# Local output projection of a gated cross-attention layer: four f32 products a tile replaced by twelve f32r products of high and low parts

### What is the reference?

```python
def local_attn(x, Wqkv, Wout):              # x: 4 x 1024 x 256, windows of 64, 8 heads of 64
    qkv = x @ Wqkv.T
    q, k, v = jnp.split(qkv, 3, axis=-1)
    q, k, v = map(towin, (q, k, v))
    ke, ve = (expand(k), expand(v))         # each window with its two neighbours
    sim = jnp.einsum('bhnid,bhnjd->bhnij', q, ke) * SCALE
    attn = jax.nn.softmax(jnp.where(valid, sim, -1000000000.0), axis=-1)
    o = jnp.einsum('bhnij,bhnjd->bhnid', attn, ve)
    o = o.transpose(0, 2, 3, 1, 4).reshape(b, n, H * DH)
    return o @ Wout.T                       # 512 -> 256, the local output projection

x = x + jnp.tanh(g_xattn[0]) * cross_attention(_layernorm(x), ctx_768, ...)
x = x + jnp.tanh(g_ffn[0]) * (routed(_layernorm(x)) + local_attn(_ln(_layernorm(x)), Wqkv, Wout_l))
```

### Which lines change?

The result of `bank_v` is copied by ScalarE as before, but into an f32r tile `OThi`; VectorE subtracts it from the bank into `OTlo`. The weights are split once into `Wohi` (ScalarE) and `Wolo` (GpSimd). TensorE makes twelve products: four of high by high, four of high by low weights, and four of low by high weights, and waits for `OTlo` ahead of the last four only. VectorE subtracts at the top of its iteration t for tile t-3; for the last tile of a row it does so among the splitting of the next row's input. The wait for the weights moves from TensorE to ScalarE, and four small tiles are allocated earlier.

```diff
--- before.py
+++ after.py
@@ -724,7 +724,9 @@
         V = s.sb("V", [P, TB, IN])
         VS = s.sb("VS", [P, TB, HP, DH])
         WoT = s.sb("WoT", [P, HP, C])
-        OT = s.sb("OT", [P, HP * P])
+        k["gam"], k["nk"], k["NK"], k["NV"] = s.sb("gam", [P, CC]), s.sb("nk", [P, HP]), s.sb("NK", [P, HP * H]), s.sb("NV", [H, IN])
+        OThi, OTlo = s.sb("OThi", [P, HP * P], F32R), s.sb("OTlo", [P, HP * P], F32R)
+        Wohi, Wolo = s.sb("Wohi", [P, HP, C], F32R), s.sb("Wolo", [P, HP, C], F32R)
         outb = s.sb("outb", [P, 2, C])
         null, ones, masked, SM, Z, one, part4 = li.null, li.ones, li.masked, li.SM, li.Z, li.one, li.part4
         blocks, fold, rows, bits, ranks, token = li.blocks, li.fold, li.rows, li.bits, li.ranks, li.token
@@ -760,7 +762,6 @@
         E = s.sb("E", [P, 3, H, 3 * W])
         hot = s.sb("hot", [P, 2, TB, P], F16)
         pT, pTe = s.sb("wpT", [P, H, P]), s.sb("wpTe", [P, HP, P])
-        k["gam"], k["nk"], k["NK"], k["NV"] = s.sb("gam", [P, CC]), s.sb("nk", [P, HP]), s.sb("NK", [P, HP * H]), s.sb("NV", [H, IN])
         bank_v, bank_o = ps[6], ps[7]
 
         w_loaded, routing_step, s_copied = s.sem("w_loaded3"), s.sem("routing_step"), s.sem("s_copied")
@@ -772,6 +773,7 @@
         recip_made, probs_made = s.sem("w_recip"), s.sem("w_probs")
         p_turned, pT_made, pTe_made = s.sem("w_p_turned"), s.sem("w_pT"), s.sem("w_pTe")
         pv_done, oT_made = s.sem("w_pv"), s.sem("w_oT")
+        oTlo_made, wohi_made, wolo_made = s.sem("w_oTlo"), s.sem("wohi_made"), s.sem("wolo_made")
         projected, z_made, out_made = s.sem("w_projected"), s.sem("z_made"), s.sem("out_made")
         k["scale_step"], k["zeroed"], k["null_loaded"], k["hw_loaded"] = scale_step, zeroed, null_loaded, hw_loaded
         k["z_made"], k["z_stored"], k["out_stored"] = z_made, z_stored, out_stored
@@ -834,6 +836,9 @@
             pool.wait_ge(k["cross_pv"], NT)
             pool.memset(k["NK"][:], 0.0).then_inc(zeroed, 1)
             pool.memset(k["NV"][:], 0.0).then_inc(zeroed, 1)
+
+            pool.wait_ge(wohi_made, 1)
+            pool.tensor_tensor(flat(Wolo[:]), flat(WoT[:]), flat(Wohi[:]).bitcast(F32), ALU.subtract).then_inc(wolo_made, 1)
 
             def gather(g, pair):
 
@@ -931,6 +936,9 @@
                         log_sum(1)
                     if first and n == 8:
                         renew(1)
+                    if first and n == GH - 1:
+                        act.wait_ge(w_loaded, 16)
+                        act.activation(flat(Wohi[:]), flat(WoT[:]), ACT.Copy).then_inc(wohi_made, 1)
                 for t in range(TB + 2):
                     u = t - 2
                     if u >= 0:
@@ -954,7 +962,7 @@
                             li.high(act, b + 1, m)
                     if u >= 0:
                         act.wait_ge(pv_done, b * TB + u + 1)
-                        act.activation(OT[:], bank_v[:], ACT.Copy).then_inc(oT_made, 1)
+                        act.activation(OThi[:], bank_v[:], ACT.Copy).then_inc(oT_made, 1)
                     if ahead:
                         li.high(act, b + 1, 3)
                     if stage == "descend" and t % (TB // 2) == TB // 2 - 1 and t < TB:
@@ -1112,6 +1120,11 @@
                     for j in range(2):
                         to, of = slice(W * j, W * (j + 1)), slice(W * (1 - j), W * (2 - j))
                         dve.tensor_copy(VS[to, t], V[of, t].rearrange("p (x j n) -> p x j n", j=2, n=DH)[:, :, j]).then_inc(vs_made, 1)
+
+            def low_values(i):
+
+                dve.wait_ge(oT_made, i + 1)
+                dve.tensor_tensor(OTlo[:], bank_v[:], OThi[:].bitcast(F32), ALU.subtract).then_inc(oTlo_made, 1)
 
             def batch_row(b, stage, first=False, last=False):
 
@@ -1158,6 +1171,8 @@
                     index_queries()
                 for t in range(TB + 3):
                     v = t - 3
+                    if 0 <= v < TB - 1 or last and v == TB - 1:
+                        low_values(b * TB + v)
                     renewed_here = stage == "descend" and t == HB
                     if stage == "descend" and t < TB and not renewed_here:
                         if t == 0:
@@ -1207,6 +1222,7 @@
                         li.low(dve, b + 1, 1)
                         li.scale_shift(dve, b + 1, 3)
                         li.low(dve, b + 1, 2)
+                        low_values(b * TB + TB - 1)
                         li.low(dve, b + 1, 3)
                     if stage == "descend" and t < TB:
                         next_sum(update_slot(b, t, 2))
@@ -1372,7 +1388,6 @@
 
                 pe.wait_ge(ylo_made, b * TB + TB)
                 if first:
-                    pe.wait_ge(w_loaded, 16)
                     pe.wait_ge(sum_kept, 1)
                 for t in range(TB + 3):
                     u, v = t - 2, t - 3
@@ -1411,6 +1426,8 @@
                     if v >= 0:
                         i = b * TB + v
                         pe.wait_ge(oT_made, i + 1)
+                        if v == 0:
+                            pe.wait_ge(wolo_made, 1)
                         if v >= 1:
                             pe.wait_ge(z_made, i)
 
@@ -1420,8 +1437,11 @@
                             pe.wait_ge(idx_made, 2)
                         if stage == "bisect" and t == TB:
                             pe.wait_ge(bit_step, 3 * TB * 2 + 3)
-                        for p in range(HP):
-                            ins = pe.matmul(bank_o[:, 0:C], OT[:, P * p:P * (p + 1)], WoT[:, p], start=(p == 0), stop=(p == HP - 1))
+                        products = [(o, w, p) for o, w in ((OThi, Wohi), (OThi, Wolo), (OTlo, Wohi)) for p in range(HP)]
+                        for n, (o, w, p) in enumerate(products):
+                            if n == 2 * HP:
+                                pe.wait_ge(oTlo_made, i + 1)
+                            ins = pe.matmul(bank_o[:, 0:C], o[:, P * p:P * (p + 1)], w[:, p], start=(n == 0), stop=(n == len(products) - 1))
                         ins.then_inc(projected, 1)
                     if ahead:
                         li.turn(pe, b + 1, 2)
```

### What does the profiler show before the change?

How to read it: one execution, slowest core, us unless ns; L and a number is a source line. 1 busy time by engine, 2 the same in 40 slices (tenths; PEclk the granted TensorE clock), 3 DMA queues, 4 the chain that set the end, 5 groups by cost and what they waited for, 6 DMA issues and landing times.

```text
span 850.2 us, 19933 instructions
## 1 busy us (share of the span) xinstructions
PE 819.9 (96%) x7374; PEld 711.6 (84%) x7374; DVE 519.6 (61%) x1498; ACT 518.9 (61%) x2088; POOL 258.4 (30%) x225
## 2 busy tenths in 40 slices
PE   7999999999999999899999999999999999998995
PEld 5789989998999899778888888888888777886774
DVE  1568876766667677853655356555776747735553
ACT  2588758776885798366764566645664366623331
POOL 1133304331422345103351124301543036643000
PEclk8999999999999999999999999999999999999998
DMA  9710100100000010200011001100011004210000
GB/s 256 251 50 27 39 27 13 37 31 20 25 27 35 14 35 29 75 2 2 27 33 44 1 2 33 45 25 2 8 39 45 14 15 155 64 56 14 7 7 12
DMA packets 31687, 34.93 MB, mean 41 GB/s; under 512 B 4144, under 2 KB 29808, under 8 KB 31600
## 3 DMA queue, kind: packets, MB, share of 16 engines
q1 hardware_dynamic: 29920, 30.80, 11.2%
q0 software_dynamic: 960, 2.62, 1.0%
q10 hardware_dynamic: 720, 0.39, 0.2%
HBM read 16.50 MB, written 13.11 MB: 35 GB/s over the span
## 4 chain that ended last, share of the span: by engine, by line
PE 83%; DVE 9%; ACT 5%; issue 1%; DMA 1%; POOL 0%; SPq 0%
PE psum L1310 15%; PE psum L686 13%; PE psum L650 11%; PE psum L1424 6%; PE psum L1445 4%; PE psum L1344 4%; PE psum L631 4%; PE psum L1455 3%; PE psum L1401 3%; PE psum L582 2%; PE psum L1351 2%; ACT cross_probs L399 2%; PE psum L1700 2%; PE psum L598 2%; PE psum L666 1%; PE psum L1432 1%
## 5 line engine op out<-in xcount | busy, mean ns | idle before, releaser
L399 ACT ACTIVATE cross_probs<-psum,cross_mx 128x77 f32<-128x77 f32 x512 | 160.7, 382 | 39.0 <-DVE cross_mx L481 38.8
L862 POOL TENSOR_TENSOR window_E<-window_E,window_wrc 128x768 f32<-128x768 f32 x64 | 93.6, 1474 | 226.8 <-DVE window_wrc L1223 226.4
L322 POOL TENSOR_TENSOR cross_probs<-cross_probs,cross_rc 128x1232 f32<-128x1232 f32 x32 | 72.1, 2252 | 207.2 <-DVE cross_rc L554 207.2
L399 ACT ACTIVATION_READ_ACCUMULATOR cross_probs<-psum,cross_mx 128x1 f32 x512 | 129.9, 264 | 0.0
L916 ACT ACTIVATE window_E<-psum,window_wmx 128x192 f32<-128x192 f32 x256 | 103.7, 437 | 23.4 <-DVE window_wmx L1172 23.3
L686 PE MATMUL psum<-cross_Uhi,cross_pThi 128*128 128x256 f32 x320 | 93.2, 291 | 2.9 <-DVE cross_pTlo L489 2.8
L686 PE MATMUL psum<-cross_Uhi,cross_pTlo 128*128 128x256 f32 x320 | 90.5, 283 | 0.0
L686 PE MATMUL psum<-cross_Ulo,cross_pThi 128*128 128x256 f32 x320 | 90.5, 283 | 0.0
L686 PEld LDWEIGHTS psum<-cross_Uhi,cross_pThi 128*128 128x128 f32 x320 | 61.1, 191 | 4.7 <-issue 2.9
L1172 DVE TENSOR_REDUCE window_wmx<-psum 128x4 f32<-128x768 f32 x64 | 58.2, 950 | 9.2 <-PE psum L1351 8.5
L1424 PE MATMUL psum<-window_WoT,window_OT 128*128 128x256 f32 x256 | 62.0, 385 | 1.0 <-ACT window_OT L957 1.0
(11 more groups left out here) (250 smaller groups left out, 1952.5 us busy)
## 6 DMA issues: line engine op xcount, KB each, us to landing
all_XR<-x SPq DMA_DIRECT2D x4, 1024.0 KB, 13.3
x_rows<-cross_x1b SPq DMA_DIRECT2D x32, 128.0 KB, 1.7
all_XR<-cross_x1b SPq DMA_DIRECT2D x32, 128.0 KB, 2.0
z_rows<-all_XR SPq DMA_DIRECT2D x32, 128.0 KB, 1.7
out<-window_outb SPq DMA_DIRECT2D x32, 128.0 KB, 1.7
window_Wst<-WqkvT SPq DMA_DIRECT2D x1, 1536.0 KB, 6.2
cross_WqT<-xWqT SPq DMA_DIRECT2D x1, 1024.0 KB, 13.9
cross_Wo<-xWo SPq DMA_DIRECT2D x1, 1024.0 KB, 15.1
```

The lines of the kernel that those rows point to most:

```text
L322: pool.tensor_tensor(pr, pr, cols(rc[:, t % 2], M), ALU.mult).then_inc(probs_made, 1)
L399: ins = act.activation(probs[:, t % 4, at], banks_s[j][:, M * hd - c0:M * (hd + 1) - c0], ACT.Exp, bias=mx[:, t % 2, hd:hd + 1], accum_out ...
L862: pool.tensor_tensor(e, e, cols(rc[:, t % 2, 4 * g:4 * g + 4], 3 * W), ALU.mult).then_inc(probs_made, 1)
```

### What were the times without the change?

| | before |
|---|---|
| time, median of 3 runs | 853.67 us (853.42 to 857.38) |
| time of the profiled execution | 852.01 us |
| its span in the profile | 850.2 us |
| TensorE products (PE), share of the span | 96% |
| VectorE (DVE), ScalarE (ACT) | 61%, 61% |
| GpSimd (POOL) | 30% |
| granted TensorE clock, mean | 0.991 |
| chain that ended last: PE, DVE, ACT | 83%, 9%, 5% |

### What was expected?

TensorE was taken to bound the kernel where the change acts; 14.4 us saved less about 4.5 us of costs gives 10 us, 853.7 to 843.7. Predicted 843.5 us, range 839.5 to 849.0.

### Did it help?

Change in run time: +0.99%.

| | before | after |
|---|---|---|
| median of 20 runs each | 851.06 us | 859.56 us |
| ratio after to before | | 1.0099, 95% interval 1.0072 to 1.0125 |
| profiled execution, its span | 852.01 us, 850.2 us | 860.98 us, 859.2 us |
| end of the first tile's projection to the end of the last one's | 349.05 us | 358.54 us |

The kernel became slower by about 1%. The last row of the table is read from the two timelines. That stretch of local attention grew by 9.49 us, and the two spans differ by 9.0 us, so the loss lies there. (Single runs of one kernel spread by some 11 us with the granted clock; of the runs with a mean granted clock of 1.000 the best took 845.77 us before, in the 25 runs made beside the experiments, and 856.14 us after.)

A forecast was written before the change was run, and what follows sets the result against it.

The forecast's parts named there:

- what stands behind the subtraction in VectorE's order: Maxima and the copy of turned probabilities on VectorE, with 0.68 us idle: copy late in some tiles, 2 to 3 us off.
- the low values are ready in time in the middle of a row: Mid-row, VectorE subtracts while TensorE scores the next tile, so the result is ready long before the last four products.
- The subtraction itself: Added on VectorE for each tile: about 0.59 us, by the same operation of the cross attention (line 489).
- Ends of rows: At batch-row ends, low values come behind scaling and splitting of the next row; three tiles mostly lose their gain, about 1 us.
- The saving: On TensorE, twelve f32r products of 1.38 us replace 1.83 us: about 0.45 us a tile, 14.4 us over 32 tiles.
- The way to the other side: VectorE late by 0.59 us in every tile, TensorE waiting: 4.5 us more, 858 us; slower by over 0.5% had chance 0.04.
- The split of the weights: Splitting the weights costs ScalarE about 1 us once, by the size of its copies.

### Why was the prediction wrong?

The forecast was 843.5 us, from 839.5 to 849.0; the median after is 859.56 us.

**Main cause.** VectorE's new subtraction of 0.69 us stands in VectorE's order ahead of work that TensorE or the next tile waits for. With the subtraction left out and all twelve products kept, the kernel took 844.97 us; with the subtraction added to the kernel before and no product changed, 862.33 us, against 850.17 us for the kernel before beside them. With only the routing sum (in the third row the routing comparison) moved ahead of the subtraction it took 857.47 us, and with the subtraction also moved ahead of the renewal of the routing threshold 851.31 us. The stretch from the end of the first tile's projection to the end of the last one's had grown by 9.49 us, and the two moves took 8.66 us off it, with all the work still there: so most of the loss was the place of one operation. They do not make the subtraction free. The stretch stayed 5.30 us longer than without it. The Trainium skill, page "TensorE: Matmul & The Clock Gate", section "Architectural detail: the array is 16× 32×32, not 1× 128×128", says that VectorE and ScalarE take their instructions strictly in order. The traces agree: the routing sum that TensorE waited for started at 527.21 us, right behind the subtraction that it does not depend on.

**The step that failed: what stands behind the subtraction in VectorE's order, priced at 2 to 3 us in all.** The forecast saw 0.68 us of idle time of VectorE ahead of the projected tile, and counted only a late copy of turned probabilities behind the subtraction. It did not follow VectorE's order from ScalarE's copy on. There the subtraction stands behind two copies of swapped values (they end at 526.57 us in the kernel after) and ahead of the routing sum, and TensorE waits for that sum before it may start the projection. In the kernel before the sum was ready at 524.57 us and TensorE at 524.60, so there was no slack for 0.69 us. VectorE's idle time lay behind the sum. The period of the fourth tile of the first two rows, from the end of one projection to the end of the next, went from 8.00 to 8.20 us, and that of the second to fifth tiles of the third row from 7.79 to 8.25; with the sum or comparison put first they went to 7.70 (7.88 in the first row) and 7.49. In the third row the subtraction had also pushed a small VectorE operation against GpSimd's work, where it took 1.42 us for 0.59. In the trace of the kernel after, TensorE waited 5.4 us in all for that sum and comparison, and 5.4 us for the low values.

**The claim that the low values are ready in time in the middle of a row held in part.** In most of these tiles the twelve products took 1.68 us from first start to last end, as they do without the subtraction. In the second and sixth tile of the first two rows they took 2.29 and 3.39 us, and in five of the eight tiles of the last row 2.00 to 2.66. Only 8 of the 31 intervals between tiles became shorter.

**The subtraction itself was priced too low.** The 0.59 us were the mean of a group with two shapes, 128x512 and 128x256. Those of 128x512 alone took 0.68 us in the kernel before, and the new one takes 0.69.

**Missed altogether: the loop of the last row.** The forecast took TensorE as the bound in every row. In the last row a tile took 7.42 us before, but a loop of VectorE and ScalarE (reciprocal, copies, statistics, maxima, exponentials) takes as long: with no subtraction and shorter products on TensorE the period is still 7.43 us. With the subtraction in the loop it is 8.03. From the end of the row's first projection to its last the loss was 1.78 us.

**Missed altogether: the renewal of the threshold.** In the second and sixth tile of the first two rows the subtraction came behind VectorE's 1.78 us wait for a logarithm. The sixth tile's period went from 5.70 to 7.11 us. Moved ahead of that wait, it went to 5.41.

**Ends of rows: the direction was right, the size too small.** The forecast said that three such tiles gain almost nothing. They lost 0.47 to 0.49 us each (5.22 to 5.69 in the second row), because the subtraction comes behind the scaling and splitting of the next row's input. With the subtraction added to f32 products, where TensorE needs its result only later, it was 5.22 again, so here the wait inside the products costs.

**The saving: right in kind, too large in size.** A tile's twelve products were priced at 1.38 us, from the 13% of the chain that the cross attention's 960 products of the same shape (line 686) hold; measured they hold TensorE for 1.54 us, and the saving is 0.29 us and not 0.45. Two things make the difference. The products of line 686 start 0.120 us apart, where a share rounded to a whole per cent gave 0.115. And they run thirty behind each other, while in a group of twelve the first start-to-start distance is 0.20 us and only the others are 0.12. With no subtraction at all the saving reached only 20 of the 31 intervals between tiles: about 5.8 us and not 14.4.

**The way to the other side** was put as 858 us: VectorE late by the whole subtraction in every tile, and TensorE waiting for it. That is near the mechanism, but that its number is near 859.56 is in part luck: it started from 853.7 us, where the kernel before took 851.06 over 20 runs, and put the loss at 4.5 us, where 8.5 were measured. Any loss of over 0.5% was given a chance of 4%. The sum that decides it, VectorE's order of work against TensorE's in one full tile, was not written down.

**The split of the weights** was priced at about 1 us. It took 1.05 us on ScalarE and 2.43 us on GpSimd, and was done some 28 us ahead of the first projection. From the last product of line 686 to the first projection it took 51.74 us in the kernel before and 51.75 in the one with split weights and no subtraction, so on the path it cost nothing.

**What stays open.** No run moved the subtraction in the last row or at the ends of the rows, where 4.7 of the 5.30 us that are left lie; whether a better place exists there is not shown.

### What carries over to other kernels?

An operation that moves to an engine with 39% idle time (VectorE before) costs nothing only if the idle time is at the place where it is put: write that engine's order over one full period, mark what the other engines wait for, and put the new operation behind the last of these, or into a gap where the engine waits anyway. Here the place of one subtraction made the stretch of local attention 358.54, 353.93 or 349.88 us long, with the same work in it. And where a period is said to be set by one engine, look for a second loop of the same length (here 7.42 us, of VectorE and ScalarE) before pricing a gain, because here it took the gain away and passed nearly the whole addition on.

### What did the runs show of the hardware?

**Some VectorE operations waited for GpSimd's.** An integer operation on four elements for each partition took very different times by what GpSimd did meanwhile. Timeline of both engines, kernel after and then kernel before (the GpSimd rows are two operations each):

```profile
625.55 2.89 POOL L867 TENSOR_TENSOR window_E<-window_E,window_wrc 128x768 f32<-128x768 f32 x2 [3.76 <-DVE window_wrc L1239]
...
626.44 0.69 DVE L1127 TENSOR_TENSOR window_OTlo<-psum,window_OThi 128x512 fp32r<-128x512 f32 x1
...
627.04 1.42 DVE L1045 TENSOR_TENSOR window_cand<-window_prefix,local_bits 128x4 int32<-128x4 int32 x1
```

```profile
612.76 2.89 POOL L862 TENSOR_TENSOR window_E<-window_E,window_wrc 128x768 f32<-128x768 f32 x2 [4.04 <-DVE window_wrc L1223]
...
613.65 0.59 DVE L1037 TENSOR_TENSOR window_cand<-window_prefix,local_bits 128x4 int32<-128x4 int32 x1
```

It took 1.42 us after and 0.59 before, and elsewhere 0.16 (at 624.42 in the kernel after). After, it starts just behind GpSimd's second operation (625.55 plus half of 2.89 is 627.00) and ends as that one ends (628.44). Before, it started 0.89 us behind GpSimd's start and ended at 614.24, as the first of the two did (612.76 plus half of 2.89 is 614.21). So beside its own time the subtraction cost VectorE 0.83 us more in such a tile of the third row, by moving this operation into GpSimd's next one. With the comparison put ahead of the subtraction it took 0.59 us again (at 621.58). The subtraction, which has one input in PSUM, took its usual 0.69 us beside GpSimd. The copies of swapped values are the same case: in the kernel before two took 0.61 us from 515.24 on, when GpSimd rested, and 2.30 us from 521.96 on, beside this GpSimd row:

```profile
521.17 2.94 POOL L862 TENSOR_TENSOR window_E<-window_E,window_wrc 128x768 f32<-128x768 f32 x2 [6.58 <-DVE window_wrc L1223]
```

The Trainium skill, page "SBUF — State Buffer", section "SBUF: two separate sides", calls the port pair that the two engines share an exclusive lock, for a VectorE operation in a two-port mode, or one with two SBUF inputs against a GpSimd operation that reads SBUF: who starts first has it for the whole instruction, and the other blocks fully. The trace agrees: the copies took 2.30 us for 0.61 and ended (524.26) just after GpSimd's second operation (521.17 plus 2.94 is 524.11), and the integer operation has both inputs in SBUF.

**TensorE's clock fell at one spot, in some executions.** The kernel without the subtraction, one stretch of 1 us (busy us and count of PE, PEld, DVE, ACT and POOL, then the granted clock):

```profile
521.00:522.00 1.00, 1.00 (x20) 0.78 (x21) 0.97 (x2) 0.00 (x0) 1.00 (x1) 0.50 0.00 0
```

The granted clock was 0.50 from 520 to 523 us, which is 1.2 GHz; 1.00 is 2.4 GHz. It fell while TensorE began to score a tile, behind a stretch of 6.8 us (510.46 to 517.25) in which the chain ran over ScalarE and VectorE, and the tile took 11.03 us for 9.81. The kernel before had the same stretch (512.24 to 519.03) and no fall in its profiled execution, nor had the kernel after; the other three kernels had a fall in that tile, and the one with the subtraction alone also in the same tile of the first row. So a difference of 1.2 us between two traces at this spot need not be an effect of an edit.
